# Window attention with the softmax reordered: positions minus maximum turned, scores made a second time, exp last

### What is the reference?

```python
x = x + conv(sign(groupnorm(x)), sign(w))
v = groupnorm(x)
# first half, windows of 64 tokens, 4 heads of 4 channels
q, k, v_ = split(xw @ w_qkv.T + b_qkv)
q = q * hc ** (-0.5)
sim = einsum('bhic,bhjc->bhij', q, k) + pos_emb
attn = softmax(sim, axis=-1)
out = einsum('bhij,bhjc->bhic', attn, v_)
# second half
fre = rfft2(x2); amp, pha = abs(fre), angle(fre)
x2 = abs(irfft2((amp * aw + ab) * exp(1j * (pha * pw + pb)) + small))
x = x + concat([x1, x2]) @ proj_w.T + proj_b
```

### What does the change do?

The positions are laid into `s_ps` by ScalarE from an untransposed table `pos_rows` (the first two units excepted), and TensorE adds the scores to them; this bank now serves only to find the maxima. The softmax operand `diff` is the positions minus the maximum, made in SBUF by VectorE for even units and by GpSimd for odd ones. TensorE turns `diff` into `t_ps` and adds the scores there a second time with q and k exchanged; ScalarE applies exp on the way out of the bank. Within a slot TensorE turns first and makes the next scores afterwards. GpSimd's program is cut into steps in slots. The release of the q and k operands moves from the first scores to the second. The head of the diff and the parts not shown rename buffers and cut GpSimd's functions without changing their operations.

```diff
             def scores(i, u):
-                free(pe, "diff_ready", CH * i + u - 1)
                 o = s_ps[u % 2]
-                for r in range(R):
-                    mm(o[:, r * P:(r + 1) * P], pos_turned, cs["ident"][:, :], is_transpose=True, start=r == 0, stop=False, skip_group_check=True)
+                if laid(i, u):
+                    pe.wait_ge(sm["pos_laid"], CH * i + u - 1)
+                else:
+                    for r in range(R):
+                        mm(o[:, r * P:(r + 1) * P], pos_turned, cs["ident"][:, :], is_transpose=True, start=r == 0, stop=False, skip_group_check=True)
...
-            def turn_probs(i, u):
-                pe.wait_ge(sm["prob_ready"], CH * i + u + 1)
+            def turned_scores(i, u):
+                pe.wait_ge(diff_ready[u % 2], (CH * i + u) // 2 + 1)
                 take_bank(("t", 0), "probT_ready", CH * i + u + 1)
                 for r in range(R):
-                    last = nc.tensor.transpose(t_ps[:, r * P:(r + 1) * P], prob[:, u % RING, r * P:(r + 1) * P], cs["ident"][:, :])
+                    mm(t_ps[:, r * P:(r + 1) * P], diff[:, u % RING, r * P:(r + 1) * P], cs["ident"][:, :], is_transpose=True, start=r == 0, stop=False, skip_group_check=True)
+                for r in range(R):
+                    qs, ks = (qk_op[i % 2][:, r, o_, u].rearrange("p h i -> p (h i)") for o_ in range(2))
+                    last = mm(t_ps[:, r * P:(r + 1) * P], ks, qs, start=False, stop=r == R - 1, skip_group_check=True)
                 last.then_inc(sm["tr_done"], 1)
...
# TensorE, each slot
+                    for i, v in behind(u - TURN_LAG, prev, cur):
+                        turned_scores(i, v)
                     for i, v in ahead(u + 1, cur, nxt):
                         scores(i, v)
-                    for i, v in behind(u - TURN_LAG, prev, cur):
-                        turn_probs(i, v)
...
# ScalarE
+            def lay_pos(i, u):
+                free(act, "max_ready", CH * i + u - 1)
+                a(s_ps[u % 2][:, :].rearrange("p (r x) -> p r x", r=R), cs["pos_rows"][:, :].unsqueeze(1).to_broadcast([P, R, P]),
+                  ACT.Copy).then_inc(sm["pos_laid"], 1)
+
             def exps(i, u):
-                act.wait_ge(sm["diff_ready"], CH * i + u + 1)
-                a(prob[:, u % RING, :], prob[:, u % RING, :], ACT.Exp).then_inc(sm["prob_ready"], 1)
-
-            def take_turned(i, u):
                 act.wait_ge(sm["tr_done"], CH * i + u + 1)
                 free(act, "pv_done", CH * i + u - 1)
-                a(probT[:, u % 2, :], t_ps[:, :], ACT.Copy).then_inc(sm["probT_ready"], 1)
+                a(probT[:, u % 2, :], t_ps[:, :], ACT.Exp).then_inc(sm["probT_ready"], 1)
...
# ScalarE, each slot
+                    for i, v in ahead(u + 1, cur, nxt):
+                        if laid(i, v):
+                            lay_pos(i, v)
                     for step in first.get(u, []):
                         step()
...
-                    for i, v in behind(u, prev, cur):
+                    for i, v in behind(u - TURN_LAG, prev, cur):
                         exps(i, v)
                     for step in side.get(u, []):
                         step()
-                    for i, v in behind(u - TURN_LAG, prev, cur):
-                        take_turned(i, v)
...
# GpSimd
+            def less_max(i, u):
+                pool.wait_ge(sm["max_ready"], CH * i + u + 1)
+                free(pool, "tr_done", CH * i + u - RING + 1)
+                tt(diff[:, u % RING, :].rearrange("p (r h j) -> p r h j", r=R, h=2),
+                                 cs["pos_rows"][:, :].rearrange("p (h j) -> p h j", h=2).unsqueeze(1).to_broadcast([P, R, 2, TOK]),
+                                 smax[:, u % RING, :].rearrange("p (r h) -> p r h", r=R).unsqueeze(3).to_broadcast([P, R, 2, TOK]), ALU.subtract).then_inc(diff_ready[1], 1)
...
             def turn(prev, cur, nxt, nx2):
-                if cur == 0:
-                    other_parts(nxt)
-                    quotient(cur)
-                    phase(cur)
...
+                run(last, at(2, 0, 0), cur, lambda: quotient(cur))
+                run(first, at(2, 2, 2), nxt, lambda: second_part(nxt))
+                run(side, at(3, 3, 3), nxt, lambda: third_part(nxt))
+                run(last, at(4, 1, 1), cur, lambda: phase(cur))
+                run(side, at(5, 4, 4), cur, lambda: whole_turns(cur))
+                run(side, 5, nxt, lambda: alternating(nxt))
+                run(side, 8, cur, lambda: spectrum(cur))
+                run(side, 9, cur, lambda: spread_spectrum(cur))
+                run(last, 11, nxt, lambda: squares(nxt))
+                run(last, at(12, 14, 14), nx2, lambda: rstd_of(nx2))
+                run(last, at(13, 14, 14), nxt, lambda: amplitudes(nxt))
+                run(last, at(14, 15, 15), nxt, lambda: shift_amplitudes(nxt))
+                for u in range(CH):
+                    for step in first.get(u, []):
+                        step()
+                    for i, v in behind(u, prev, cur):
+                        if v % 2 == 1:
+                            less_max(i, v)
...
# VectorE, each slot
+                        find_max(i, v)
+                        if v % 2 == 0:
+                            less_max(i, v)
```

More of the change, by code:

```diff
@@ L199, in lay_out @@
     out["pos"] = pos.transpose(0, 3, 1, 2).reshape(P, P)
+    out["pos_rows"] = out["pos"].T
     for name in ("amp_w", "amp_b", "pha_w", "pha_b"):
@@ L209 @@
     "weights": ("conv",),
-    "middle": ("pick", "sel", "fh", "wv", "b_v", "v_ones", "pos", "fh32", "fw", "even_head", "odd_head", "low_rows", "high_rows"),
+    "middle": ("pick", "sel", "fh", "wv", "b_v", "v_ones", "pos", "pos_rows", "fh32", "fw", "even_head", "odd_head", "low_rows", "high_rows"),
     "last": ("wa", "b_out", "re_rows", "im_rows", "amp_w", "amp_b", "pha_w", "pha_b", "inv_w", "inv_h", "wx"),
@@ L308, in build @@
         x2 = sb("x2", [P, T * H])
-        smax = sb("smax", [P, 2, 2 * R])
-        prob = sb("prob", [P, RING, BANK])
+        smax = sb("smax", [P, RING, 2 * R])
+        diff = sb("diff", [P, RING, BANK])
         probT = sb("probT", [P, 2, BANK])
@@ L335, in build @@
             rec_ready quo_ready atan_ready arg_ready trig_ready g_ready p_done p_ready y_done x2_ready
-            s_done diff_ready prob_ready tr_done probT_ready pv_done even_ready au_ready att_ready att_done
+            pos_laid s_done max_ready even_diff_ready odd_diff_ready tr_done probT_ready pv_done even_ready au_ready att_ready att_done
             out_ready out_stored mid_in conv_in""".split()
@@ L339, in build @@
         xin_in = [sm["even_xin_in"], sm["odd_xin_in"]]
+        diff_ready = [sm["even_diff_ready"], sm["odd_diff_ready"]]
         rows_in = [sm["even_rows_in"], sm["odd_rows_in"]]
@@ L350, in free, with laid @@
                 eng.wait_ge(sm[name], count)
+        def laid(i, u):
+            return (i, u) not in ((0, 0), (0, 1))
         def landing(i):
-            return prob[:, 0:2, :].rearrange("p b x -> p (b x)") if i == 1 else xin
+            return diff[:, 0:2, :].rearrange("p b x -> p (b x)") if i == 1 else xin
         def front_bank(i, s):
@@ L431, in spread_rows @@
                 if i >= 2:
-                    sp.wait_ge(sm["s_done"], CH * (i - 1))
+                    sp.wait_ge(sm["tr_done"], CH * (i - 1))
                 if n == 2:
@@ L946, in turn @@
                 for u in range(CH):
+                    for i, v in ahead(u + 1, cur, nxt):
+                        if laid(i, v):
+                            lay_pos(i, v)
                     for step in first.get(u, []):
                         step()
-                    if u % GRP == GRP - 1:
-                        for i, v in behind(u - TURN_LAG - 2, prev, cur):
+                    for i, v in behind(u - TURN_LAG - 2, prev, cur):
+                        if v % GRP == GRP - 1:
                             even_heads(i, v // GRP)
-                    for i, v in behind(u, prev, cur):
+                    for i, v in behind(u - TURN_LAG, prev, cur):
                         exps(i, v)
@@ L1002, in rstd_of, with second_part @@
                 tt(rstd[:, :], var_eps[:, :], minus_half[:, :], ALU.pow).then_inc(sm["rstd_ready"], 1)
-            def other_parts(i):
+            def second_part(i):
                 n, = pieces(i)
@@ L1011, in other_parts, with third_part @@
                 copy(qk_parts[:, 1, :], qkf[:, :]).then_inc(sm["part2_ready"], 1)
+            def third_part(i):
+                n, = pieces(i)
                 pool.wait_ge(sm["part2_ready"], n + 1)
@@ L1052, in amplitudes, with shift_amplitudes @@
                 tt(den[:, :], den[:, :], amp2[:, :], ALU.add).then_inc(sm["den_ready"], 1)
+            def shift_amplitudes(i):
                 st.then(tt(amp[:, :], amp2[:, :], cs["amp_w"][:, :], ALU.mult))
@@ L1069, in phase, with whole_turns @@
                 st.then(tt(pha[:, :], pha[:, :], cs["pha_w"][:, :], ALU.mult))
```

(42 more changed lines are left out.)

### What did one profiled run look like?

How to read it: one execution, slowest core, us unless ns; L and a number is a source line. 1 busy time by engine, 2 the same in 40 slices (tenths; PEclk the granted TensorE clock), 3 DMA queues, 4 the chain that set the end, 5 groups by cost and what they waited for, 6 DMA issues and landing times.

```text
span 252.4 us, 5767 instructions; the slowest of 8 cores (247.5 to 252.4 us)
## 1 busy us (share of the span) xinstructions
PE 224.3 (89%) x2219; PEld 167.5 (66%) x2219; DVE 193.2 (77%) x367; ACT 163.3 (65%) x293; POOL 101.9 (40%) x164
## 2 busy tenths in 40 slices
PE   5688795975999999999999998899998999999891
PEld 1433473664677788778658887678776967877671
DVE  1053797796678899999858999997768779777862
ACT  2246741679677959874935899729759877856400
POOL 0000145788527435592450645854913370520000
PEclk9999999798899999999999999999999679999999
DMA  4990288937994000203896001018990000003003
GB/s 96 224 311 17 65 240 167 236 130 218 233 217 86 0 3 3 84 4 134 216 224 179 0 3 60 27 70 235 217 232 1 3 1 3 3 0 87 0 0 86
DMA packets 11900, 25.97 MB, mean 103 GB/s; under 512 B 1376, under 2 KB 6880, under 8 KB 11744
## 3 DMA queue, kind: packets, MB, share of 16 engines
q1 hardware_dynamic: 11264, 25.13, 39.3%
q10 hardware_dynamic: 608, 0.46, 0.8%
HBM read 17.19 MB, written 8.39 MB: 101 GB/s over the span
## 4 chain that ended last, share of the span: by engine, by line
PE 56%; DVE 14%; ACT 11%; issue 6%; POOL 1%; ACTq 1%; DMA 1%; DVEq 0%; POOLq 0%
PE s_ps L634 9%; PE t_ps L645 9%; PE o_ps L656 6%; PE a_ps L540 5%; PE s_ps L637 4%; PE a_ps L579 3%; PE a_ps L612 3%; ACT probT L884 3%; PE a_ps L613 3%; DVE smax L1272 2%; PE m_ps L594 2%; PE a_ps L678 2%; PE a_ps L621 2%; DVE prob L1281 2%; ACT prob L878 1%
## 5 line engine op out<-in xcount | busy, mean ns | idle before, releaser
L878 ACT ACTIVATE prob<-prob 128x512 f32<-128x512 f32 x64 | 40.4, 630 | 21.4 <-DVE prob L1281 20.9
L1272 DVE TENSOR_REDUCE smax<-s_ps 128x8 f32<-128x512 f32 x64 | 43.4, 678 | 12.8 <-PE s_ps L637 12.7
L884 ACT ACTIVATE probT<-t_ps 128x512 f32<-128x512 f32 x64 | 37.8, 591 | 15.6 <-PE t_ps L645 15.1
L645 PE MATMUL t_ps<-c_ident,prob 128*128 128x128 f32 x256 | 40.0, 280 | 7.9 <-ACT probT L884 7.8
L1281 DVE TENSOR_TENSOR prob<-s_ps,smax 128x512 f32<-128x512 f32 x64 | 44.2, 691 | 2.2
L634 PE MATMUL s_ps<-c_ident,c_middle 128*128 128x128 f32 x256 | 42.1, 288 | 1.9 <-DMA qk_op<-qk_rows 1.7
L634 PEld LDWEIGHTS s_ps<-c_ident,c_middle 128*128 128x128 f32 x256 | 29.1, 147 | 11.9 <-issue 8.8
L645 PEld LDWEIGHTS t_ps<-c_ident,prob 128*128 128x128 f32 x256 | 27.8, 144 | 9.9 <-issue 5.1
L656 PE MATMUL o_ps<-probT,v_op 128*32 128x128 f32 x512 | 27.7, 289 | 0.3 <-ACT probT L884 0.3
L637 PE MATMUL s_ps<-qk_op 96*128 96x128 bf16 x256 | 25.5, 223 | 0.0
L637 PEld LDWEIGHTS s_ps<-qk_op 96*128 96x128 bf16 x256 | 20.4, 100 | 0.9
(11 more groups left out here) (154 smaller groups left out, 445.5 us busy)
## 6 DMA issues: line engine op xcount, KB each, us to landing
qk_op<-qk_rows SPq DMA_DIRECT2D x24, 256.0 KB, 9.4
qk_rows<-qk_blocks SPq DMA_DIRECT2D x9, 512.0 KB, 3.0
qk_op<-qk_rows SPq DMA_DIRECT2D x6, 512.0 KB, 8.2
out<-out_sb SPq DMA_DIRECT2D x8, 256.0 KB, 7.2
xin<-x SPq DMA_DIRECT2D x6, 256.0 KB, 9.7
qk_op<-qk_rows SPq DMA_DIRECT2D x8, 192.0 KB, 6.8
qk_rows<-qk_blocks SPq DMA_DIRECT2D x3, 384.0 KB, 5.5
c_last<-in_last SPq DMA_DIRECT2D x1, 1105.0 KB, 13.6
```

The lines of the kernel that those rows point to most:

```text
L645: last = nc.tensor.transpose(t_ps[:, r * P:(r + 1) * P], prob[:, u % RING, r * P:(r + 1) * P], cs["ident"][:, :])
L878: a(prob[:, u % RING, :], prob[:, u % RING, :], ACT.Exp).then_inc(sm["prob_ready"], 1)
L884: a(probT[:, u % 2, :], t_ps[:, :], ACT.Copy).then_inc(sm["probT_ready"], 1)
L1272: st.did(v_.tensor_reduce(smax[:, u % 2, :], seg, AX.X, ALU.max))
```

### What were the times without the change?

| | value |
|---|---|
| time, median of 3 | 252.78 us (252.05 to 252.83) |
| profiled execution: its own time | 254.2 us |
| its span, slowest core (3) | 252.4 us |
| spans of the 8 cores | 247.5 to 252.4 us |
| busy: PE / PEld / DVE / ACT / POOL | 224.3 / 167.5 / 193.2 / 163.3 / 101.9 us |
| chain that ended last, by engine | PE 56%, DVE 14%, ACT 11%, issue 6% |
| ScalarE exp, one (x64) | 630 ns |
| VectorE maxima, one (x64) | 678 ns |

### Did it help?

Change in run time: +3.5%.

The changed kernel took 261.57 us (median of 4 runs, 261.5 to 263.75), the kernel before 252.81 us in the same comparison: a ratio of 1.0352, 95% interval 1.0286 to 1.0419. It is 8.8 us slower; 242 us was forecast. The profiled execution took 263.75 us; its cores span 255.8 to 262.0 us.

The account below looks back on a forecast made before the run. The prediction took TensorE to bound the kernel, with VectorE close behind. From 252.8 us it took off 13 us of TensorE relief and added 2 us for stretches where hand-offs set gaps, giving about 242 us, range 236 to 249.5.

Parts of the forecast that it names:

- most of TensorE's saving should reach the end: Whole kernel: TensorE's relief, taken as 13 us, should mostly shorten the run, little of it in the first turn and at low clock.
- TensorE bounds the kernel where the change acts: Steady stretch: TensorE sets the time, busy 55.17 of 56 us, with VectorE close behind at 50.23.
- I take 13 us: TensorE's relief: 16 us less by the busy sums, lowered to 13 us because neighbouring matmuls overlap.
- the 16 us of the sum: TensorE: 42.1 us of f32 matmuls removed, 25.5 us of bf16 score matmuls added, counted for 62 of 64 units.
- The score bank's release keeps its length: Score bank: maximum and subtraction before, maximum and then 0.59 us of ScalarE now, so its release takes as long.
- loses half of its subtractions: VectorE: 32 subtractions of 691 ns go away, 22 us less.
- 1.07 us estimated: GpSimd: gains 32 subtractions of 1.07 us each, 34 us in all, on an engine busy 26.29 of 56 us.
- The way named for the other side: Three-engine hand-off sets the pace, GpSimd's extra subtractions delay the spectrum: no saving, some 4 us added, about 257 us; slower 0.11.

### Why was the prediction wrong?

The main cause of the slowdown: the step "most of TensorE's saving should reach the end" failed. The positions leave TensorE, 42 us of work, and only 5.2 us of that reach the end: in the stretch where TensorE had been busy 55.17 of 56 us it is busy 49.82 us and still gets less work done, as it now waits for other engines, and after such waits its clock falls. What was added costs more: 10.3 us for the reordered softmax with its second scores, and 3.0 us for GpSimd's subtractions. Runs that stand between the two kernels give these three differences; the kernel before took 253.43 us beside them, so they split 8.1 us:

- GpSimd's program in slots, with its 32 subtractions added to the kernel before into a spare buffer: +3.0 us (256.44 against 253.43 us).
- Going on from there to the changed softmax with TensorE still laying the positions (266.73 us): +10.3 us. That holds the second scores, some 26 us of new TensorE work, with exp behind them, the turn ahead of the next scores, and VectorE's subtraction out of SBUF. No run takes these apart.
- Giving the positions to ScalarE (261.57 us): -5.2 us, where 42 us of TensorE's work go away.

The split goes by steps in one order; single parts do not add up freely, as the same laying by ScalarE put alone into the kernel before, on top of ScalarE's two other passes, made it 25 us slower (278.78 us).

How much of this is the clock? The traces give the time of an image (from its first maximum to that of the next, for the fourth to its last) on cores that kept clock 1.00 throughout it. The first image had lower clock in every kernel and is left out. In us:

```
image                                            2      3      4
kernel before                                  52.2   47.5   38.5
  with GpSimd's subtractions added             54.1   47.5   39.2
changed kernel, TensorE laying the positions   56.6   51.6   40.0
changed kernel                                 53.7   49.6     -    (40.3 at clock 0.83)
  GpSimd's subtraction cut to 8 columns        52.5   48.8     -
  two gaps of TensorE filled with matmuls      53.7   49.6   37.8
```

At full clock the laying by ScalarE gives back 7.1 us in these three images, of about 32 us of TensorE's work (three quarters of 42), so most of the relief is lost without any fall of the clock; the fall takes 2.5 us of it back in the fourth image (the row with the filled gaps has that image at full clock). The second and third images are 3.6 us slower than before at full clock, and 2.0 us of that go when GpSimd's subtraction is cut to 8 columns.

Point by point:

- "TensorE bounds the kernel where the change acts" was right of the kernel before, which was busy 55.17 of 56 us in its steadiest stretch. It did not stay right once the work was taken away. Busy time in that stretch fell to 49.82 us while fewer matmuls were done in it (572 against 610), and VectorE's stayed near its old size, 47.26 against 50.23 us.
- "I take 13 us" for TensorE's relief was right as work: the second scores cost 26.6 us for the 25.5 us that were assumed. (They are added in all 64 units and not in 62, which makes the 16 us of the sum 15.3.) The step that failed is the next one, "most of TensorE's saving should reach the end": of the 42 us taken off 5.2 us arrived, and the step that holds the 26 us of new work cost 10.3 us.
- "The score bank's release keeps its length" compared two durations (691 ns of VectorE, 596 ns of ScalarE) and left out ScalarE's order. The laying stands behind table loads and copies: at 195 us on core 0 a 1.28 us load and a 0.43 us square root ran first, and TensorE stood 1.38 us. On the slowest core such waits sum to 8.3 us, and to 38.8 us when TensorE makes the next scores ahead of the turn; the kernel then took 293.50 us.
- The clock was left out. The mean granted clock fell from about 0.98 to 0.94 on the median cores, with 13.7 us at half clock, 1.2 GHz, in the fourth image of every core. Filling two gaps of 1.38 us with matmuls that compute nothing removed that stretch on three cores, shortened it on four and left it on one, and brought the kernel to 258.93 us, 2.6 us faster. This agrees with the Trainium skill, TensorE: Matmul & The Clock Gate, "What's actually happening", which says that the clock gate is throttled by default and recent activity of the array releases it.
- VectorE "loses half of its subtractions", 22 us: it lost 4.9 us of busy time. More than half of that term was eaten by two slower instructions: the subtraction grew from 691 to 906 ns as it moved from PSUM to SBUF operands, 6.9 us in all, and `qk_blocks` by 5.7 us in all. With the subtractions added on GpSimd to the kernel before, `qk_blocks` grew alike (510 to 694 ns). Smaller groups that read SBUF took most of the rest (the largest, `sums_of`, from 8.0 to 10.6 us).
- GpSimd's subtraction was sized well (1.07 us estimated, 1.09 measured) but counted as free, since it ran on an engine with room. Cutting it to 8 columns gave 258.69 us, 2.9 us faster.
- The way named for the other side, 257 us, had ScalarE's laying set the pace and GpSimd's load hold back the spectrum. It had the direction, but its cause only in part. TensorE does wait for the laying, 8.3 us, yet with the laying back on TensorE the kernel was 5.2 us slower still. The spectrum's chain was not seen to cost: from the last maximum to the end core 0 took 20.6 us before and 20.8 us after. What that way lacked was the clock and VectorE's contention with GpSimd.

What stays open: which part of the reordered softmax costs the 10.3 us; the 1.6 us by which the second and third images are slower than before at full clock even without GpSimd's load; and the first image, 46.5 to 48.6 us before and 49.1 to 50.8 us after, at unequal clocks. The 2.6 us of the clock and the 2.9 us of GpSimd's load were each measured against the changed kernel, not together. The changed kernel is also built with `dynamic_dma_scratch_size=4096`, which the kernel before is not, and no run has that alone.

### What carries over to other kernels?

When an engine looks like the bound, ask what it would stand for if it had less to do. Here 42 us taken off TensorE were worth 5.2 us. A new hand-off should be early enough to cover what the engine that hands over has ahead of it: with the turn ahead of the scores TensorE stood 8.3 us for laid positions, with the scores first 38.8 us. An instruction moved from PSUM to SBUF operands on VectorE is not the same instruction when GpSimd is busy. Look at the granted clock stage by stage: after a gap of a bit more than a microsecond the fourth image took 2.6 us longer, and filler in two such gaps was worth more than its time, while filler in most slots made the kernel 5.7 us slower.

### What did the runs show of the hardware?

TensorE's clock after a gap: on core 0 of the changed kernel TensorE stood 1.38 us within a stretch in which it was otherwise busy (2.98 of 4 us), and from about 1.1 us after the gap it had 13.7 us of half clock. With matmuls that compute nothing in the gap (3.80 of 4 us busy) core 0 kept full clock there, though two later windows of 4 us held only 2.63 and 2.10 us of work. Four of the eight cores, with the same matmuls in the gap, had 10 to 14 us of half clock all the same, so filling the gap is not enough by itself.

VectorE beside GpSimd: two instructions of the changed kernel on core 0, from its timeline, first with GpSimd at work on SBUF, then with GpSimd idle.

```profile
107.56 1.37 POOL L1003 TENSOR_SCALAR qk_parts<-qkf 128x1024 bf16<-128x1024 f32 x1
...
107.95 1.13 DVE L1337 TENSOR_SCALAR sums_of<-att_u,c_middle 128x256 f32<-128x256 f32 x1
...
108.90 1.07 POOL L1015 TENSOR_TENSOR diff<-c_middle,smax 128x512 f32<-128x512 f32 x1
...
109.11 1.14 DVE L1338 SCALAR_TENSOR_TENSOR sums_of<-att_u,c_middle,sums_of 128x256 f32<-128x256 f32 x1
```

```profile
200.63 0.25 DVE L1337 TENSOR_SCALAR sums_of<-att_u,c_middle 128x256 f32<-128x256 f32 x1
200.93 0.48 DVE L1338 SCALAR_TENSOR_TENSOR sums_of<-att_u,c_middle,sums_of 128x256 f32<-128x256 f32 x1
```

The first takes 1.13 us instead of 0.25 us and ends at 109.08 us, just after the GpSimd instruction beside it (108.93 us); the second takes 1.14 us instead of 0.48 us. The tile's own view of the changed kernel gives the spread (min, median, max in ns):

```profile
L1315 DVE TENSOR_REDUCE smax<-s_ps x64: 622/680/693, 43.3 to 241.2; 128x8 f32<-128x512 f32 x64
L1321 DVE TENSOR_TENSOR diff<-c_middle,smax x32: 691/794/1837, 44.0 to 240.2; 128x512 f32<-128x512 f32 x32
L1015 POOL TENSOR_TENSOR diff<-c_middle,smax x32: 1040/1042/1491, 48.9 to 241.9; 128x512 f32<-128x512 f32 x32
```

The reduction out of PSUM never exceeds 693 ns, and the old subtraction out of PSUM kept 692 ns in the kernel before with 32 subtractions added on GpSimd; the subtraction with two SBUF inputs goes from 691 to 1837 ns, and GpSimd's from 1040 to 1491 ns. The trace agrees with the Trainium skill, SBUF — State Buffer, "SBUF: two separate sides", where VectorE and GpSimd share one pair of ports that is held for a whole instruction, by GpSimd or by a VectorE instruction in a two-port mode or with two SBUF inputs (the latter only against a GpSimd instruction that reads SBUF), while the other is blocked.
